# An RWKV time-mix stage: scans begin between two mixtures, GpSimd adds the mixtures and writes the initial states, six histories, a tile-wise head and another tail

## The chip, the cores and the metric

The kernel runs on the 8 NeuronCores of one Trainium2 chip; two cores share one element of the batch of 4. Each core runs the same program with its own data, and no core waits for another within it. The metric is the device time of the slowest core, in microseconds (us). Engines are named PE (TensorE, matmuls), DVE (VectorE), ACT (ScalarE), POOL (GpSimd) and SP (SyncE, which only issues DMAs here).

## The reference

Four layers follow one another: an RWKV block (time mixing, then channel mixing), a latent cross attention with an MLP, a grouped-query cross attention, and a gated cross attention. The change touches the RWKV block alone. Its time mixing, for x of 512 tokens by 512 channels in 32 heads of 16 channels, is:

```python
xa = _ln(x, ln1_w, ln1_b)
sx = shift(xa) - xa                      # the token before, state[:, 1] ahead of the first
t = jnp.tanh((xa + sx * maa_x) @ maa_w1).reshape(B, L, 5, -1)
m = jnp.einsum('blfd,fdc->blfc', t, maa_w2)     # five mixtures w, k, v, r, g
xw, xk, xv, xr, xg = (xa + sx * (maa_j + m_j) for each j)
w = exp(-exp(time_decay + jnp.tanh(xw @ decay_w1) @ decay_w2))
r, k, v, g = xr @ Wr.T, xk @ Wk.T, xv @ Wv.T, silu(xg @ Wg.T)
def step(s, inp):                        # s: 16 x 16 per head
    a = k_l[..., :, None] * v_l[..., None, :]
    out = jnp.einsum('bhs,bhst->bht', r_l, faaaa * a + s)
    return a + w_l[..., None] * s, out
y = groupnorm_per_head(outs) * gn_w + gn_b
x = x + y * g @ Wo.T
```

Channel mixing begins with another layer norm over x (`ln2`), a token shift and three projections.

## The kernel before

`time_mix` (lines 148 to 668) is the first stage; `channel_mix` follows behind a barrier of all engines (line 93). Inside a stage each engine has its own program, in the order in which its lines are written; engines meet only at semaphores. Nothing reorders them, so an instruction that waits holds back all that is written behind it on its engine.

**Head.** SP loads x in four token tiles, eight small tensors (`small`), the mixing weights and the projection weights. DVE takes the moments of each token tile, ACT the root, DVE normalizes all tiles (`xn`, L579). PE waits for all of `small` and for `xn`, then turns the 16 blocks of 128x128, channel tile by channel tile (L418); ACT copies each turned channel tile to `xaT` (L334), DVE makes the token shift `sx` and `xxx`.

**Mixtures.** For each of the five mixtures PE makes four products (L437), DVE multiplies by `sx` (L605, into two buffers `tmp`), POOL adds `xaT` (L300). For r DVE does both (L596, L600). The projections (L450) follow: v, the decay w, k, and then r, all for the first channel tile, before the loop begins. v is split into three bfloat16 parts and brought by 12 DMAs of SP into `vstack` (L289).

**Scans.** The state has 16 x 16 numbers per head; 128 channels by 16 values of the second index make 16 steps per channel tile (`ct`), 64 steps n in all (`NS`), with m = n mod 16. At each step PE spreads one row of v over its head's partitions (`spread_v`, L503, three PSUM banks, the next may start when scan n-3 is done), DVE multiplies it by k (`update`, L615) and scans along the 512 tokens (`scan`, L625) into one of `NH` = 4 histories; ACT writes the initial state into the history's first column (`put_s0`, L376), POOL multiplies the history by r (L315, eight buffers `rs`), and PE gathers four such products at a time into `yacc` (`gather_batch`, L514), `GATHER_LAG` = 7 steps behind. The scan n waits for the POOL product n-4. Beside the steps PE makes the next channel tile's projections one quarter per step (`beside`), the head sums for the group norm of the last channel tile (L465), and DVE works its output up (`own_token`, `scale`, `gate`).

`own_token(ct-1)` (L633, L637) reads `yacc` at m = 5 and frees it; the gather of the new channel tile is the first to need it free, at m = 7.

**Tail.** After the last scan, PE makes the product with `Wo` (`output`, L548) in four token tiles, each over four channel tiles, and DVE adds it to x (L668). `channel_mix` then loads three small tensors, takes the moments of x, normalizes and turns it (L748).

## Time and profile before

| | us |
|---|---|
| median of 3 runs (lowest, highest) | 898.14 (892.39, 992.07) |
| the profiled execution's own time | 891.33 |
| its span on the slowest core (core 2) | 889.5 |
| spans of the eight cores | 879.4 to 889.5 |
| `time_mix`, to the block start of `channel_mix` on core 2 | 213.7 |
| of it, the first to the last scan's start | 66.1 to 194.5 |

The span is the time from the first to the last instruction of one core; the device time of the same execution is 1.8 us more. The profile shows the slowest core. The granted clock is the share of full speed that TensorE was given, 1.00 for 2.4 GHz and 0.50 for 1.2 GHz. Idle time is put down to the instruction that seems to have ended it; a wait for two things is put down to one of them.

### The profile page before, as it was taken

How to read it: one execution, taken by the hardware profiler on the slowest of the kernel's cores; microseconds unless marked ns; L12 is line 12 of the kernel's file. 1: busy time of each engine (PE TensorE's matmuls, PEld its weight loads, DVE VectorE, ACT ScalarE, POOL GpSimd, SP SyncE). 2: the span in 40 equal slices, each digit the busy share in tenths (PEclk: the TensorE clock that was granted, in tenths of full speed). 3: DMA queues.
4: the chain of work that ended last, by engine and by line, in shares of the span. 5: the costliest groups of instructions: out<-in, count | busy, mean ns of one | idle time of the engine just before them, and what ended most of it. 6: DMA issues, size and time to landing. Idle time of an engine off the chain costs nothing. (4 is left out here: it accounts for less than half of the span.)

```text
span 889.5 us, 11980 instructions; the slowest of 8 cores (879.4 to 889.5 us)
## 1 busy us (share of the span) xinstructions
PE 785.1 (88%) x4276; PEld 427.0 (48%) x4280; DVE 540.5 (61%) x1026; ACT 385.8 (43%) x708; POOL 194.5 (22%) x259
## 2 busy tenths in 40 slices
PE   4996897776999999999995999669999989998997
PEld 2342232223444454566662764446666645545663
DVE  4349898884433432688861004439999946427882
ACT  3122143223201120498882310229899943215882
POOL 0536675650000030121100000611130000102310
PEclk9999899868999999999998899969999999999999
DMA  8300000002902061376701981930230001235640
GB/s 238 118 17 18 0 18 19 0 0 69 314 4 94 1 136 31 66 150 134 149 2 41 321 295 36 257 82 13 37 49 2 1 1 55 57 62 118 140 99 24
DMA packets 20249, 72.68 MB, mean 82 GB/s; under 512 B 6528, under 2 KB 9728, under 8 KB 14432
## 3 DMA queue, kind: packets, MB, share of 16 engines
q0 software_dynamic: 6656, 29.37, 16.5%
q1 hardware_dynamic: 13536, 42.55, 15.6%
q8 instruction: 35, 0.57, 0.3%
q14 instruction: 22, 0.18, 0.1%
HBM read 40.45 MB, written 0.52 MB: 46 GB/s over the span
## 5 line engine op out<-in xcount | busy, mean ns | idle before, releaser
L1452 DVE CUSTOM_DVE_ANT_0 a2x_probs<-a2x_score,a2x_mask_add 128x1024 f32<-128x1024 f32 x64 | 78.0, 1219 | 18.4 <-PE a2x_score L1277 16.7
L1169 ACT ACTIVATE a2x_probs<-a2x_probs,a2x_least 128x1024 f32<-128x1024 f32 x64 | 73.5, 1148 | 29.4 <-DVE a2x_least L1452 29.3
L625 DVE TENSOR_TENSOR_SCAN tm_hist<-tm_wT,tm_state_s,tm_vspread 128x512 f32<-128x512 f32 x64 | 81.4, 1272 | 0.0
L1291 PE MATMUL a2x_turn<-a_ident,a2x_probs 128*128 128x128 f32 x512 | 71.5, 282 | 1.0 <-ACT a_early L1028 0.7
L1291 PEld LDWEIGHTS a2x_turn<-a_ident,a2x_probs 128*128 128x128 f32 x512 | 55.5, 142 | 26.0 <-issue 24.0
L1169 ACT ACTIVATE a1x_probs<-a1x_probs,a1x_least 128x1536 f32<-128x1536 f32 x32 | 50.2, 1568 | 35.6 <-DVE a1x_least L1459 35.6
L1291 PE MATMUL a1x_turn<-a_ident,a1x_probs 128*128 128x128 f32 x384 | 59.7, 279 | 3.7 <-DVE a_early L1030 2.7
L1291 PEld LDWEIGHTS a1x_turn<-a_ident,a1x_probs 128*128 128x128 f32 x384 | 42.5, 140 | 26.1 <-issue 20.2
L615 DVE TENSOR_TENSOR tm_vspread<-tm_vspread,tm_kT 128x512 f32<-128x512 f32 x64 | 43.5, 680 | 12.4 <-PE tm_vspread L503 12.2
L1030 DVE COPY a_early<-a2x_turn 128x512 f32<-128x512 f32 x64 | 44.0, 687 | 5.5 <-PE a2x_turn L1291 5.5
L315 POOL TENSOR_TENSOR tm_sx<-tm_rT,tm_hist 128x512 f32<-128x512 f32 x32 | 40.9, 1280 | 26.8 <-DVE tm_hist L625 25.0
L1277 PE MATMUL a1x_score<-a1x_k_stack,a1x_q_stack 128*128 128x512 f32 x96 | 45.1, 480 | 1.3 <-DVE a1x_v L1436 1.0
L1028 ACT ACTIVATE a_early<-a1x_turn 128x512 f32<-128x512 f32 x64 | 38.0, 597 | 18.9 <-PE a1x_turn L1291 18.2
L1102 POOL DMA_DIRECT2D a1x_k_stack<-a1x_k_part x32 | 15.8, 508 | 136.6 <-PE a1x_score L1277 88.3
L1169 ACT ACTIVATE a3x_probs<-a3x_probs,a3x_least 128x1024 f32<-128x1024 f32 x32 | 36.5, 1142 | 21.0 <-DVE a3x_least L1452 21.0
L315 POOL TENSOR_TENSOR tm_xn<-tm_rT,tm_hist 128x512 f32<-128x512 f32 x32 | 41.4, 1295 | 18.6 <-DVE tm_hist L625 18.6
L1277 PE MATMUL a2x_score<-a2x_k_stack,a2x_q_stack 64*128 64x512 f32 x128 | 29.5, 464 | 16.8 <-DMA a2x_q_stack<-a2x_q_part 15.1
L1452 DVE CUSTOM_DVE_ANT_0 a3x_probs<-a3x_score,a3x_mask_add 128x1024 f32<-128x1024 f32 x32 | 39.1, 1223 | 8.0 <-PE a3x_score L1277 7.9
L503 PE MATMUL tm_vspread<-tm_vstack,tm_spread 96*128 96x512 bf16 x64 | 26.2, 415 | 19.7 <-DVE tm_hist L625 19.5
L1452 DVE CUSTOM_DVE_ANT_0 a1x_probs<-a1x_score,a1x_mask_add 128x512 f32<-128x512 f32 x64 | 41.4, 684 | 1.2 <-PE a1x_score L1277 1.2
L1028 ACT ACTIVATE a_early<-a2x_turn 128x512 f32<-128x512 f32 x64 | 38.1, 595 | 7.3 <-PE a2x_turn L1291 7.0
L1291 PE MATMUL a3x_turn<-a_ident,a3x_probs 128*128 128x128 f32 x256 | 39.5, 279 | 1.5 <-DVE a3x_v L1438 1.0
(297 smaller groups left out, 1487.3 us busy)
## 6 DMA issues: line engine op xcount, KB each, us to landing
a1x_k_stack<-a1x_k_part POOLq DMA_DIRECT2D x32, 384.0 KB, 7.0
mlp_w<-in_mlp_w SPq DMA_DIRECT2D x8, 1024.0 KB, 17.1
a3x_k_stack<-a3x_k_part POOLq DMA_DIRECT2D x32, 256.0 KB, 4.6
a_early<-in_ctxT SPq DMA_DIRECT2D x2, 2048.0 KB, 23.3
a_early<-in_a_wq SPq DMA_DIRECT2D x3, 1024.0 KB, 22.6
x_all<-in_a_wo SPq DMA_DIRECT2D x3, 1024.0 KB, 6.0
a_early<-in_a_wk SPq DMA_DIRECT2D x2, 1024.0 KB, 18.6
a_early<-in_a_wv SPq DMA_DIRECT2D x2, 1024.0 KB, 23.5
```

Source lines behind the costliest of these rows:

```text
L315: nc.gpsimd.tensor_tensor(rs[n % NR], rT[:, ct, :], hist[n % NH][:, 0:T], ALU.mult).then_inc(rs_ready, 1)
L503: nc.tensor.matmul(vspread_banks[n % NV][:], spread[0:96, jj, :], vstack[ct % 2][:, g, :], start=True, stop=True).then_inc(vspread_full[n ...
L615: nc.vector.tensor_tensor(vspread_banks[n % NV][:], vspread_banks[n % NV][:], kT[:, ct, :], ALU.mult).then_inc(kv_made, 1)
L625: nc.vector.tensor_tensor_scan(hist[n % NH][:, 1:T + 1], wT[:, ct, :], vspread_banks[n % NV][:], state_s[:, ct, j:j + 1], ALU.mult, ALU.ad ...
L1028: nc.scalar.activation(dst, src, ACT.Copy).then_inc(turn_p.frees((n, c)), 1)
L1030: nc.vector.tensor_copy(dst, src).then_inc(turn_p.frees((n, c)), 1)
L1102: pool.dma_start(k_stack[at % NKS][to:to + HD], k_part[part][rows:rows + HD, h:h + KW, :]).then_inc(k_stacked[at % NKS], DMA)
L1169: nc.scalar.activation(prob[n % NSM][:], prob[n % NSM][:], ACT.Exp, scale=-1.0, bias=least[:, n % NSM, at:at + 1], accum_out=den[:, n:n + ...
L1277: last = nc.tensor.matmul(score.bank((n, piece))[:, lo:lo + 512], q_stack[g % NSTACK][rows, h, qs], k_stack[at % NKS][rows, h % KW, ks], s ...
L1291: last = nc.tensor.transpose(turn_p.bank((n, c))[:, i * P:(i + 1) * P], prob[n % NSM][:, kt * P:(kt + 1) * P], ident[:])
L1452: nc.vector.tensor_tensor_reduce(out=prob[n % NSM][:, lo:hi], in0=score.bank((n, c))[:, 0:hi - lo], in1=add, scale=S_SCALE, scalar=3e38, o ...
```

## The change

- **Start of the scans.** PE spreads the first row of v after the projection of k, then makes the mixture r, spreads the second, makes the mixture g, spreads the third, and projects r. DVE makes `update(0)`, the four products of r and one of g, then the first scan; three of g stand between the first scans. POOL adds `xaT` in all five mixtures.
- **POOL in the loop** writes the initial states (`put_s0`, a copy of 128x1, one step ahead) and makes the products r times k at m = 10 of their own channel tile, formerly at m = 13 of the one before.
- **Six histories** for four; the scan n waits for product n-6. The gathers lag 8 steps, `own_token` is at m = 4.
- **Projections beside the steps** begin at m = 3 for the second channel tile; the parts of v are subtracted on PE (`leave`) at m = 8 and 10 there, at 5 and 7 for the others.
- **Head.** Moments, root and normalization go by token tile; PE turns blocks token tile by token tile, and so each channel tile is complete only in the last four of 16 blocks. `yacc` serves as the fourth bank.
- **Tail.** For two token tiles the first two channel tiles of the `Wo` product are made at m = 8 and 13 of the last channel tile (`early_sum`), kept by ACT and added by POOL. DVE adds and takes the moments for `channel_mix` tile by tile. Two small activations stand where the function tables change.

```diff
...
-    NH, NR, NV = 4, 8, 3
-    GATHER_LAG = 7
+    NH, NR, NV = 6, 8, 3
+    GATHER_LAG = 8
...
-        G_KEPT = {(2, 0): 0, (3, 0): 1, (3, 5): 2, (3, 9): 3}
+        FIRST_AT = {0: 3, 1: 0, 2: 0}
+        LEAVE_AT = {(ct, at + 5 + 2 * part): part for ct, at in FIRST_AT.items() for part in range(2)}
+        SUM_AT = {8: 0, 13: 1}
+        G_KEPT = {0: (), 1: (), 2: (0,), 3: (1, 2, 3)}
...
-            if ct + 1 < CT and m in (0, 4, 8):
-                items.append(("vkr"[m // 4], ct + 1))
+            if ct in FIRST_AT and m - FIRST_AT[ct] in (0, 4, 8):
+                items.append(("vkr"[(m - FIRST_AT[ct]) // 4], ct + 1))
...
+            if ct == CT - 1 and m in SUM_AT:
+                items.append(("sum", SUM_AT[m]))
...
+        turned_x = place.ring("turned_x", vspread_banks + [yacc_bank], list(range(CT)))
...
-                if f == 3:
-                    continue
...
-            r_times_k(0)
+            def put_s0(n):
+                ct, j, g, jj = step_of(n)
+                if n >= NH:
+                    pool.wait_ge(rs_ready, n - NH + 1)
+                nc.gpsimd.tensor_copy(hist[n % NH][:, 0:1], state_s[:, ct, j:j + 1]).then_inc(s0_put, 1)
+
+            def add_sum(tt):
+                pool.wait_ge(*work.drained(("sum", tt)))
+                nc.gpsimd.tensor_tensor(x_all[:, tt, :], product_sum[:, tt, :], x_all[:, tt, :], ALU.add
+                                        ).then_inc(sum_added, 1)
+
+            pool.wait_ge(small_loaded, DMA * len(small))
+            put_s0(0)
             for n in range(NS):
                 ct, j, g, jj = step_of(n)
+                if n + 1 < NS:
+                    put_s0(n + 1)
                 pool.wait_ge(scan_done, n + 1)
                 pool.wait_ge(s0_put, n + 1)
+                if n % HD_TM == 0:
+                    pool.wait_ge(*work.drained(("r", ct)))
                 if n >= NR:
                     pool.wait_ge(y_read, (n - NR) // NG_J + 1)
                 nc.gpsimd.tensor_tensor(rs[n % NR], rT[:, ct, :], hist[n % NH][:, 0:T], ALU.mult).then_inc(rs_ready, 1)
-                if n % HD_TM == 13 and ct + 1 < CT:
-                    r_times_k(ct + 1)
+                if n % HD_TM == 10:
+                    r_times_k(ct)
+                if n == NS - 5:
+                    add_sum(0)
+            add_sum(1)
...
-            for n in range(NS):
-                ct, m = divmod(n, HD_TM)
-                put_s0(n)
+            for ct in range(CT):
+                for g in G_KEPT[ct]:
+                    keep("g", g)
                 if ct + 1 < CT:
-                    if m in (5, 6, 7):
-                        part_v(ct + 1, m - 5)
-                    if m == 9:
-                        keep("k", ct + 1)
-                    if m == 13:
-                        keep("r", ct + 1)
-                if (ct, m) in G_KEPT:
-                    keep("g", G_KEPT[ct, m])
-                if ct and m == 11:
+                    for part in range(3):
+                        part_v(ct + 1, part)
+                    keep("k", ct + 1)
+                else:
+                    keep_sum(0)
+                if ct:
                     square(ct - 1)
-                if ct and m == 13:
+                if ct + 1 < CT:
+                    keep("r", ct + 1)
+                else:
+                    keep_sum(1)
+                if ct:
                     deviation(ct - 1)
+            nc.scalar.activation(eps_log[:], eps[:], ACT.Ln)
...
+            nc.scalar.activation(eps_root[:], eps[:], ACT.Sqrt)
...
+            for tt in range(TT):
+                pe.wait_ge(xn_ready, tt + 1)
+                for ct in range(CT):
                     last = nc.tensor.transpose(turned_x.bank(ct)[:, tt * P:(tt + 1) * P],
                                                xn[:, tt, ct * P:(ct + 1) * P], ident[:])
-                last.then_inc(turned_x.fills(ct), 1)
+                    if tt == TT - 1:
+                        last.then_inc(turned_x.fills(ct), 1)
...
-            mixing_of(3)
-            mixing_of(4)
-            project("r", 0)
...
+            def early_sum(tt):
+
+                pe.wait_ge(w_loaded["Wo"], DMA)
+                pe.wait_ge(yg_ready, 2)
+                pe.wait_ge(*work.empty(("sum", tt)))
+                for ct in range(2):
+                    last = nc.tensor.matmul(work.bank(("sum", tt))[:], yg[:, ct, tt * P:(tt + 1) * P], weights["Wo"][:, ct, :],
+                                            start=ct == 0, stop=ct == 1)
+                last.then_inc(work.fills(("sum", tt)), 1)
+
             for n in range(NS):
                 ct, m = divmod(n, HD_TM)
                 spread_v(n)
+                if n == 0:
+                    mixing_of(3)
+                if n == 1:
+                    mixing_of(4)
+                if n == 2:
+                    project("r", 0)
...
+                if (ct, m) in LEAVE_AT:
+                    leave(ct + 1, LEAVE_AT[ct, m])
...
+                    first = 2 if tt < 2 else 0
+                    if ct == first and tt < 3:
...
             own_key(CT - 1)
-            pe.wait_ge(w_loaded["Wo"], DMA)
-            output(0)
+            gather_batch(NS // NG_J - 2)
+            output(0, [3])
+            output(1, [3])
             gather_batch(NS // NG_J - 1)
-            output(1, [0])
+            output(2, [0])
             centred(CT - 1)
-            output(1, [1])
+            output(2, [1])
             variances(CT - 1)
-            output(1, [2, 3])
-            output(2)
+            output(0, [2])
+            output(1, [2])
+            output(2, [2, 3])
             output(3)
...
+            moments_of(0)
+            for tt in range(1, TT):
+                moments_of(tt)
+                normalize(tt - 1)
+            normalize(TT - 1)
 
...
             update(0)
+            for ct in range(CT):
+                shift(3, ct)
+            shift(4, 0)
...
                 scan(n)
-                if ct and m == 5:
+                if n == 0:
+                    shift(4, 1)
+                    shift(4, 2)
+                if n == 1:
+                    shift(4, 3)
+                if ct and m == 4:
                     own_token(ct - 1)
                 if ct and m == 14:
...
-            gate(CT - 2)
+                if ct == CT - 1 and m == 15:
+                    gate(CT - 2)
...
             for tt in range(TT):
                 dve.wait_ge(*o_ring[tt].filled(("o", tt)))
-                nc.vector.tensor_tensor(x_all[:, tt, :], o_ring[tt].bank(("o", tt))[:], x_all[:, tt, :], ALU.add)
+                if tt < 2:
+                    dve.wait_ge(sum_added, tt + 1)
+                nc.vector.tensor_tensor(x_all[:, tt, :], o_ring[tt].bank(("o", tt))[:], x_all[:, tt, :], ALU.add
+                                        ).then_inc(x_summed, 1)
+                dve.wait_ge(x_summed, tt + 1)
+                nc.vector.bn_stats(stats[:, tt, :], x_all[:, tt, :]).then_inc(x_step, 1)
+            for tt in range(TT):
+                dve.wait_ge(x_step, tt + 1)
+                nc.vector.bn_aggr(moments[:, tt, :], stats[:, tt, :])
...
-            act.wait_ge(ln_step, 2 * TT)
-            nc.scalar.activation(deviation_x[:], mv[:, :, 1], ACT.Sqrt, bias=eps[:]).then_inc(deviation_ready, 1)
+            act.wait_ge(eps_ready, 1)
+            nc.scalar.activation(deviation_x[:], moments[:, :, 1], ACT.Sqrt, bias=eps[:]).then_inc(deviation_ready, 1)
...
-            nc.vector.memset(eps[:], EPS)
-            for tt in range(TT):
-                nc.vector.bn_stats(stats[:, tt, :], x_all[:, tt, :]).then_inc(ln_step, 1)
-            for tt in range(TT):
-                dve.wait_ge(ln_step, tt + 1)
-                nc.vector.bn_aggr(mv[:, tt, :], stats[:, tt, :]).then_inc(ln_step, 1)
+            nc.vector.memset(eps[:], EPS).then_inc(eps_ready, 1)
...
```

**Where VectorE begins to scan.** VectorE's rows around the first scans. `tm_mixed_r` and `tm_tmp` are products of a mixture with `sx`, `tm_vspread` is an update, `tm_hist` a scan. Before:

```order
L596 SCALAR_TENSOR_TENSOR tm_mixed_r<-tm_work,tm_columns,tm_sx 128x512
L600 TENSOR_TENSOR tm_mixed_r<-tm_mixed_r,tm_xaT 128x512
L605 SCALAR_TENSOR_TENSOR tm_tmp<-tm_work,tm_columns,tm_sx 128x512 x4
L615 TENSOR_TENSOR tm_vspread<-tm_vspread,tm_kT 128x512 x2
L625 SCALAR_TENSOR_TENSOR tm_hist<-tm_wT,tm_state_s,tm_vspread 128x512
L615 TENSOR_TENSOR tm_vspread<-tm_vspread,tm_kT 128x512
L625 SCALAR_TENSOR_TENSOR tm_hist<-tm_wT,tm_state_s,tm_vspread 128x512
```

Now:

```order
L656 TENSOR_TENSOR tm_vspread<-tm_vspread,tm_kT 128x512
L643 SCALAR_TENSOR_TENSOR tm_tmp<-tm_work,tm_columns,tm_sx 128x512 x5
L656 TENSOR_TENSOR tm_vspread<-tm_vspread,tm_kT 128x512
L666 SCALAR_TENSOR_TENSOR tm_hist<-tm_wT,tm_state_s,tm_vspread 128x512
L643 SCALAR_TENSOR_TENSOR tm_tmp<-tm_work,tm_columns,tm_sx 128x512 x2
L656 TENSOR_TENSOR tm_vspread<-tm_vspread,tm_kT 128x512
L666 SCALAR_TENSOR_TENSOR tm_hist<-tm_wT,tm_state_s,tm_vspread 128x512
L643 SCALAR_TENSOR_TENSOR tm_tmp<-tm_work,tm_columns,tm_sx 128x512
L656 TENSOR_TENSOR tm_vspread<-tm_vspread,tm_kT 128x512
L666 SCALAR_TENSOR_TENSOR tm_hist<-tm_wT,tm_state_s,tm_vspread 128x512
```

The first update and the first two scans moved ahead of the last products; the four adds of r left VectorE.

**The end of TensorE's loop.** From the last spreads to the `centre` product of the last channel tile (`gather` into `tm_yacc`, `tm_bonus` is `own_key`, `tm_Wo` the output). Before:

```order
L503 MATMUL tm_vspread<-tm_vstack,tm_spread 128x512 x4
L514 MATMUL tm_yacc<-tm_xn,tm_gather 32x512 x4
L465 MATMUL tm_work<-tm_rk,tm_bonus 128x512
L548 MATMUL tm_vspread<-tm_Wo,tm_xaT 128x512 x3
L548 MATMUL tm_work<-tm_Wo,tm_xaT 128x512
L514 MATMUL tm_yacc<-tm_sx,tm_gather 32x512 x4
L548 MATMUL tm_vspread<-tm_Wo,tm_xaT 128x512
```

Now:

```order
L524 MATMUL tm_vspread<-tm_vstack,tm_spread 128x512
L555 MATMUL tm_work<-tm_Wo,tm_xaT 128x512 x2
L524 MATMUL tm_vspread<-tm_vstack,tm_spread 128x512 x2
L489 MATMUL tm_work<-tm_rk,tm_bonus 128x512
L537 MATMUL tm_yacc<-tm_xn,tm_gather 32x512 x4
L588 MATMUL tm_work<-tm_Wo,tm_xaT 128x512 x2
L537 MATMUL tm_yacc<-tm_sx,tm_gather 32x512 x4
L588 MATMUL tm_vspread<-tm_Wo,tm_xaT 128x512
L489 MATMUL tm_work<-tm_tanhd,tm_centre 128x512
```

Of the four output products ahead of the last gather two are left, two others now stand in the loop, and the gather before the last moved behind the loop.

## Rows read from the trace of the kernel before

**Rows 1.** All cores: span and mean granted clock.
```profile
core 2: 889.5 us, clock 0.955
```

**Rows 2.** Page, costliest groups: count | busy us, mean ns | idle before.
```profile
L625 DVE TENSOR_TENSOR_SCAN tm_hist<-tm_wT,tm_state_s,tm_vspread 128x512 f32<-128x512 f32 x64 | 81.4, 1272 | 0.0
```

**Rows 3.** Timeline: start us, duration us, engine, line, instruction, [idle <-releaser].
```profile
8.93 1.92 DVE L579 TENSOR_SCALAR tm_xn<-x_all,tm_mv,tm_rstd 128x512 f32<-128x512 f32 x4
...
10.95 3.55 PE L418 MATMUL tm_vspread<-tm_ident,tm_xn 128*128 128x128 f32 x16 [10.95 <-DVE tm_xn L579]
...
12.75 2.75 ACT L334 ACTIVATE tm_xaT<-tm_vspread,tm_columns 128x512 f32<-128x512 f32 x4
```

**Rows 4.** Timeline from the keys' projection to the third scan.
```profile
47.56 3.54 SPq L289 DMA_DIRECT2D tm_vstack<-tm_vlow  x4
...
51.56 3.60 PE L437 MATMUL tm_work<-tm_tanh,tm_maa_w 128*128 128x512 f32 x8
...
59.00 4.59 POOL L300 TENSOR_TENSOR tm_mixed_g<-tm_tmp,tm_xaT 128x512 f32<-128x512 f32 x4 [12.04 <-DVE tm_tmp L605]
...
59.07 5.10 PE L450 MATMUL tm_work<-tm_mixed_r,tm_Wr 128*128 128x512 f32 x8 [0.17 <-DVE tm_tmp L605]
...
61.24 0.75 DVE L605 SCALAR_TENSOR_TENSOR tm_tmp<-tm_work,tm_columns,tm_sx 128x512 f32<-128x512 f32 x1 [0.29 <-POOL tm_mixed_g L300]
...
69.65 1.27 DVE L625 TENSOR_TENSOR_SCAN tm_hist<-tm_wT,tm_state_s,tm_vspread 128x512 f32<-128x512 f32 x1
```

**Rows 5.** DMA issues, 40 to 60 us: count, KB, us to landing.
```profile
tm_vstack<-tm_vlow SPq DMA_DIRECT2D x4, 32.0 KB, 2.4
```

**Rows 6.** Timeline at the first channel-tile boundary.
```profile
103.27 1.27 DVE L625 TENSOR_TENSOR_SCAN tm_hist<-tm_wT,tm_state_s,tm_vspread 128x512 f32<-128x512 f32 x1
...
105.16 0.69 DVE L637 TENSOR_TENSOR tm_tanhd<-tm_yacc,tm_tanh 128x512 f32<-128x512 f32 x1
...
106.00 1.67 PE L514 MATMUL tm_yacc<-tm_xn,tm_gather 128*32 128x512 f32 x8 [2.78 <-POOL tm_sx L315]
...
107.59 2.08 PE L450 MATMUL tm_work<-tm_mixed_k,tm_Wk 128*128 128x512 f32 x2
...
110.24 0.70 DVE L615 TENSOR_TENSOR tm_vspread<-tm_vspread,tm_kT 128x512 f32<-128x512 f32 x1 [2.60 <-PE tm_vspread L503]
```

**Rows 7.** Waits of VectorE, 66:200: us in total, times, longest us.
```profile
DVE tm_vspread L615 <- PE tm_vspread L503: 9.8, 5, 2.8
```

**Rows 8.** Timeline of GpSimd in the scan loop.
```profile
192.26 1.27 POOL L315 TENSOR_TENSOR tm_sx<-tm_rT,tm_hist 128x512 f32<-128x512 f32 x1 [0.50 <-DVE tm_hist L625]
...
195.86 1.69 POOL L315 TENSOR_TENSOR tm_sx<-tm_rT,tm_hist 128x512 f32<-128x512 f32 x1 [0.56 <-DVE tm_hist L625]
```

**Rows 9.** Groups by shape, GpSimd: count | busy us, mean ns | idle before.
```profile
L1118 POOL MEMSET a1x_zero<- 128x1 f32 x1 | 0.1, 98 | 71.3 <-POOLq L93 71.3
```

**Rows 10.** One stretch: busy of PE, PEld, DVE, ACT, POOL; PEclk.
```profile
187.40:194.50 7.10, 4.64 (x12) 1.25 (x13) 7.10 (x9) 1.93 (x4) 4.28 (x4) 0.50 0.00 0
```

**Rows 11.** Timeline of the tail and the next stage.
```profile
198.44 1.06 PE L514 MATMUL tm_yacc<-tm_sx,tm_gather 128*32 128x512 f32 x8
...
206.91 0.75 DVE L647 SCALAR_TENSOR_TENSOR tm_xaT<-tm_tmp,tm_columns,tm_mixed_w 128x512 f32<-128x512 f32 x1
...
209.37 0.69 DVE L668 TENSOR_TENSOR x_all<-tm_vspread,x_all 128x512 f32<-128x512 f32 x1 [1.71 <-PE tm_vspread L548]
...
213.78 2.47 DVE L773 BATCH_NORM_STATS2 cm_stats<-x_all 128x6 f32<-128x512 f32 x4
...
217.12 1.92 DVE L781 TENSOR_SCALAR cm_xn<-x_all,cm_mv,cm_rstd 128x512 f32<-128x512 f32 x4
...
219.10 1.57 PEld L748 LDWEIGHTS cm_turned_x<-cm_ident,cm_xn 128*128 128x128 f32 x8 [8.03 <-DMA cm_is_half<-in_cm_is_half]
```

**Rows 12.** The same timeline on core 0.
```profile
213.31 2.48 DVE L773 BATCH_NORM_STATS2 cm_stats<-x_all 128x6 f32<-128x512 f32 x4
...
216.30 0.19 ACT L726 ACTIVATE cm_xcT<-cm_columns 128x4 f32<-128x4 f32 x1
```

More of the change, by code:

```diff
@@ L145, with time_mix @@
               "faaaa", "state_x")
-def time_mix(nc, x_in, x_all, w, constants):
+def time_mix(nc, x_in, x_all, moments, w, constants):
     DM, DD = 32, 64
@@ L667, in _, with channel_mix @@
                 dve.wait_ge(*o_ring[tt].filled(("o", tt)))
-                nc.vector.tensor_tensor(x_all[:, tt, :], o_ring[tt].bank(("o", tt))[:], x_all[:, tt, :], ALU.add)
+                if tt < 2:
[4 more added lines that the diff above has]
+                nc.vector.bn_stats(stats[:, tt, :], x_all[:, tt, :]).then_inc(x_step, 1)
+            for tt in range(TT):
+                dve.wait_ge(x_step, tt + 1)
+                nc.vector.bn_aggr(moments[:, tt, :], stats[:, tt, :])
 CM_COLUMNS = ("ln2_w", "ln2_b", "fmaa_k", "fmaa_r", "state_x")
-def channel_mix(nc, x_all, own, w, constants, prefetch):
+def channel_mix(nc, x_all, moments, own, w, constants, prefetch):
     EPS = 1e-5
@@ L1656, in network @@
             t, loaded, loads = inputs_of("a1", of_a1)
[L1657 removed]
+            channel_mix(nc, x_all, moments, own, lay["cm"], lay["const"], loads)
             attention(nc, "a1", x_all, own, y, t, loaded, lay["a1"], lay["a1"]["mask"])
```

102 lines of the change are left out of this document (42 added, 60 removed).

## The prediction

> **What bounds the kernel now.** I read the cores' spans first, then the page's costliest groups, then timelines of the one stage that the change touches, then the waits. The profiled execution took 891.33 us, 1.8 more than the span of its slowest core [rows 1], and 6.8 under the median of 898.14 (fastest run 892.39). All sums are made against the profiled execution on core 2.
>
> The scan loop fills most of the stage. 64 scans take 1.27 us each, with no idle time of their own [rows 2]. With update and scan overlapping a little, VectorE needs 1.77 us a step: GpSimd, which follows it product by product, works 1.27 us and idles 0.50 [rows 8]. So VectorE is the bound, and what the change can win is the time in which it does not scan: before the loop, and in waits. It waited 9.8 us in five waits, all for a spread row of v from TensorE, the longest 2.8 [rows 7]. One is 0.4 us at the loop's start, three are at the channel-tile boundaries (2.60 in the one shown, at 110.24), one late in the loop.
>
> How such a wait arises is in [rows 6]. TensorE goes into the first gather of a new channel tile early and stands 2.78 us, until 106.00. The row names a GpSimd product, but what it needs is `yacc`, which `own_token` on VectorE frees at 105.16 + 0.69 = 105.85. Behind the gather stand a quarter projection (2.08 us for one product of two passes, at the low clock that the stand left behind; 0.9 is its warm price) and then the next spread. VectorE runs dry although it had caused the delay itself.
>
> **Head.** Normalizing ended at 10.85, TensorE turned the 16 blocks from 10.95 in 3.55 us, 0.22 each, and ScalarE, busy with constants until then, took up the first channel tile at 12.75 [rows 3]. Normalizing by tile can end some 0.9 earlier, but TensorE also waits for the small tensors, which on this core came at the same time, so nothing is won. Turned token tile by token tile, the first channel tile is complete after 13 blocks, at 10.95 + 13 x 0.22 = 13.8, where it was ready ahead of ScalarE. **+1.0 us**, which everything up to the scans inherits. Bounds: 0, if the small tensors come much earlier than the last normalization, and +1.4.
>
> **Start of the scans.** Before, TensorE made the mixtures of r and g (3.60 us each) and the r projection (5.10, partly at a low clock) ahead of the loop, and the third scan began at 69.65 [rows 4]. Now the first spread follows k, at 51.56 + 1.0. It needs the twelve DMAs of v: the last issue ended at 51.10, each issue is about 0.6 long and lands 2.4 after it began [rows 4, 5], so 52.9 + 1.0 = 53.9, or 53.3 with a quick landing; I take 53.5. From there TensorE needs 0.4 + 3.6 + 0.4 + 3.6 + 0.4 + 3.6 + 0.4 = 12.4 until the fourth row is spread, the update follows at 66.1, the third scan at 66.7. VectorE and GpSimd have about as long a chain beside it: products of 0.75 that wait for GpSimd's adds (one with 0.29 of wait is in [rows 4]), adds of 4.59 / 4 = 1.15. Four adds of r went to GpSimd, which has nothing else there; that costs nothing unless GpSimd becomes the longer chain. GpSimd's first product waits for r and for the last add of g, some 67; the six histories let scans run on until 73. Third scan 66.7 for 69.65: **-3.0 us**, the head's loss included. Bounds: -4.4 (no head loss), -1.5 (r projection at 5.10 again).
>
> **Boundaries.** `own_token` is a step earlier, the gather a step later, so `yacc` is free when TensorE comes. TensorE's work per step (spread 0.4, a quarter projection 0.9, gather or head sum) then stays near 1.77, with 1.6 us of room before VectorE notices. The four long waits go: 9.8 less the 0.4 at the start, **-9.4 us**. Bounds: 0 and -10.2, as each wait also breaks an overlap.
>
> What is late next: the parts of the second channel tile's v. Their last subtraction moved from step 7 to 10. SP then issues 12 DMAs, some 8.5 us with landing, by scan 15, just when its spread is due; **+0.3** (0 to 2). In the last channel tile TensorE has little to do and its granted clock was 0.50, the 1.2 GHz level [rows 10], for 7 us. The two early sums are two products each there, 1.8 us warm and 4.2 at the low clock (2 x 2.08, [rows 6]), in steps with room for 3.4; ScalarE's deviation, which stands behind the second, can then come late for `scale`. Nothing at the full clock, up to 4.5 at the low one; the second sum lies where the clock was low, the first where it may still be high: **+1.5**.
>
> **GpSimd in the loop.** Each step gets a copy of 128x1. No row shows such a copy; the lowest neighbour is a fill of that size, 0.10, the highest a whole product, 1.27 [rows 8, 9]. I take 0.15, since it moves as little as the fill: within the 0.50 of idle time, so nothing. ScalarE's 64 small writes go away; it was never waited for in the loop.
>
> **Tail.** The last product ended at 195.86 + 1.69 = 197.55 [rows 8], but the last gather began at 198.44 [rows 11] behind four output products; with two it can begin at once, -0.8. In the last six steps GpSimd has two more operations of 1.27 (r times k, the first add), against about 0.3 of slack a step and a `scale` on VectorE: +0.4. From the last gate (ended 207.66) to the first add (209.37) were 1.71 us. VectorE then added at TensorE's pace of 0.86 and ended at 209.37 + 3 x 0.86 + 0.69 = 212.6, and channel mix's first row is at 213.78; now add and moments make 1.4 a tile, 4 x 1.4 + 0.4 = 6.0, so it ends at 209.0 + 6.0 = 215.0, and the next block starts 2.3 later. There 2.47 + 0.4 of moments are gone ahead of normalizing (1.92), but on core 2 turning waited for the small tensors until 219.10, 5.3 after the block's start [rows 11]: +2.3 here. On core 0 they had come by 216.30, 3.0 after its first moments [rows 12], and the chain of normalizing is then the end: about -0.2. **+1.0** between these.
>
> **Sum.** 891.3 - 3.0 - 9.4 + 0.3 + 1.5 + 1.0 = 881.7 us. The profiled execution was 1 us under the fastest run, so I say **882 us**; its own range is 877 to 888 by these bounds, taken half together.
>
> **Rivals.**
> *Slower: the copies.* GpSimd has room for about 0.5 us a step: 1.89 on the average for VectorE with its extra work, less 1.27 and 0.1 for the other operations. If one copy costs x, the loop grows by 63 (x - 0.5): 0 at 0.5, the whole gain of 10 at 0.66, 48 at 1.27 (930). At 0.9 it is 907. For it: every one of the copies is an instruction with its own start. Against: the fill at 0.10. 7%.
> *The waits stay.* `own_token` also needs the previous tile's last gather, which moved to the very step (20) of `own_token`. TensorE runs nearly three steps ahead, and the products it gathers are older still; if it loses that lead, VectorE waits there, and -9.4 shrinks to about 0: 891. Chance 13%.
> *The low clock decides.* Both sums at the low clock and the deviation late, 3 us more: 885, or 888 with late DMAs of v. [rows 10] speak for it; against it, the stand of 2.8 us that went before the last low stretch is gone. 17%. The Trainium skill ("TensorE: Matmul & The Clock Gate", Part 1) says that the throttled state is the default and activity releases it; by that rule alone the sparse last channel tile would run at 1.2 GHz throughout, the time of this rival. [rows 10] agree with it.
> *More is won.* Full clock, quick small tensors, the broken overlaps: 881.7 - 1.5 - 1.2 - 0.8 - 1 = 877. 18%.
>
> **The numbers.** Forecast 45%, the four rivals as given. A difference of 2% is about what runs of this kernel can tell from none; 2% under the median is 880.2, which the forecast's lower half, the larger gain, and a run like the fastest one reach: faster 0.25, same 0.68, slower 0.07. The range of 8 in 10 goes from 874 (larger gain and its scatter) to 895 (waits stay, runs spread by 6).
>
> **What would show it.** Right: third scan near 66.7; scans 1.77 apart through m = 4 to 8; no wait for a spread over 0.5 before the last channel tile; last scan's start near 183 for 194.5; the copies under 0.2 us, GpSimd still idle in each step; ScalarE's first `xaT` near 13.8; channel mix's start about 2 later after the last scan. Wrong: GpSimd without idle time and VectorE waiting for its products; waits for `yacc` at m = 4; TensorE at 0.50 with VectorE waiting at m = 9 or 14. The time would be missed most by a copy dearer than 0.5 us.

## Result and profile after

The changed kernel took **884.54 us** (median of 8 runs, 880.55 to 962.03), beside 893.89 us for the kernel before in runs of the same session. The ratio is 0.989, 95% interval 0.986 to 0.993: 1.1% faster, within the 2% called "same". The forecast was 882 with a range of 874 to 895. In some executions the cores of one die show a lower granted clock and the time is some per cent longer; ratios here leave such runs out, medians do not, so where they disagree the ratio counts.

The profiled execution took 886.38 us. First the spans of its cores, with the granted clock, to be set beside [rows 1]:

```profile
core 0: 874.0 us, clock 0.974
core 1: 884.6 us, clock 0.964
core 2: 864.9 us, clock 0.978
...
core 7: 873.8 us, clock 0.971
```

The slowest core now stands 20 us above the fastest. One core's trace therefore does not tell what the change did. I read four instants on each of the eight cores and took their means:

| us, mean of eight cores | third scan | last scan | third to last | TensorE begins turning for channel mix |
|---|---|---|---|---|
| before | 69.8 | 194.0 | 124.2 | 218.8 |
| changed | 66.7 | 184.5 | 117.8 | 208.9 |

TensorE's turning for channel mix begins 9.9 us sooner in the mean; the rest of the program is unchanged (666.5 us before, 666.3 after, 660 to 671 on single cores). The scans cost what they did in [rows 2]:

```profile
L666 DVE TENSOR_TENSOR_SCAN tm_hist<-tm_wT,tm_state_s,tm_vspread 128x512 f32<-128x512 f32 x64 | 81.3, 1271 | 0.0
```

What changed are VectorE's waits for a spread row, 9.8 us in five in [rows 7]. In the same stretch after, on core 1 and then on core 2 (us in total, times, longest):

```profile
DVE tm_vspread L656 <- PE tm_vspread L524: 5.4, 4, 1.7
```
```profile
DVE tm_vspread L656 <- PE tm_vspread L524: 1.7, 1, 1.7
```

The boundary shown in [rows 6] looks so now (core 1, timeline: start, duration, engine, line, idle before):

```profile
102.86 0.69 DVE L678 TENSOR_TENSOR tm_tanhd<-tm_yacc,tm_tanh 128x512 f32<-128x512 f32 x1
...
105.40 0.39 PE L524 MATMUL tm_vspread<-tm_vstack,tm_spread 96*128 96x512 bf16 x1 [1.63 <-DVE tm_hist L666]
...
105.72 1.06 PE L537 MATMUL tm_yacc<-tm_xn,tm_gather 128*32 128x512 f32 x8
...
106.71 1.13 PE L474 MATMUL tm_work<-tm_mixed_r,tm_Wr 128*128 128x512 f32 x2
```

`yacc` is free at 103.55, two microseconds before the gather comes. TensorE still stands 1.63 us, but for a scan: VectorE spends 1.3 us on `own_token` in one piece. Here the clock held, 1.06 for the gather. At the next boundary of the same core the stand is the same and the clock is not:

```profile
136.36 0.61 PE L524 MATMUL tm_vspread<-tm_vstack,tm_spread 96*128 96x512 bf16 x1 [1.63 <-DVE tm_hist L666]
...
136.90 1.94 PE L537 MATMUL tm_yacc<-tm_xn,tm_gather 128*32 128x512 f32 x8
...
138.76 2.08 PE L474 MATMUL tm_work<-tm_mixed_r,tm_Wr 128*128 128x512 f32 x2
...
141.31 0.70 DVE L656 TENSOR_TENSOR tm_vspread<-tm_vspread,tm_kT 128x512 f32<-128x512 f32 x1 [1.46 <-PE tm_vspread L524]
```

Cores 1 and 4 have this and a wait of 0.60 behind it; the other six do not. Two more waits remain. Near 93, five cores wait 1.1 to 2.0 us. In the last channel tile, six wait 1.6 to 1.7. Core 1 shows both:

```profile
88.11 0.59 PE L524 MATMUL tm_vspread<-tm_vstack,tm_spread 96*128 96x512 bf16 x1 [1.69 <-DMA tm_vstack<-tm_vlow]
...
88.63 1.94 PE L537 MATMUL tm_yacc<-tm_xn,tm_gather 128*32 128x512 f32 x8
...
90.49 2.08 PE L474 MATMUL tm_work<-tm_mixed_v,tm_Wv 128*128 128x512 f32 x2
...
93.03 0.70 DVE L656 TENSOR_TENSOR tm_vspread<-tm_vspread,tm_kT 128x512 f32<-128x512 f32 x1 [1.75 <-PE tm_vspread L524]
...
169.60 0.61 PE L524 MATMUL tm_vspread<-tm_vstack,tm_spread 96*128 96x512 bf16 x1 [1.84 <-DVE tm_hist L666]
...
170.13 1.94 PE L537 MATMUL tm_yacc<-tm_xn,tm_gather 128*32 128x512 f32 x8
...
172.00 2.44 PE L555 MATMUL tm_work<-tm_Wo,tm_xaT 128*128 128x512 f32 x4
...
174.69 0.70 DVE L656 TENSOR_TENSOR tm_vspread<-tm_vspread,tm_kT 128x512 f32<-128x512 f32 x1 [1.62 <-PE tm_vspread L524]
```

All have one pattern: TensorE stands, the granted clock falls to its lower level (on some cores only within the gather, 1.64 in the last tile of core 2), and a projection or sum behind the gather makes the next row late. The stands at 105.40, 136.36 and 169.60 are one and the same thing at the three boundaries: the spread waits for a scan that stands behind `own_token`. The gather that lags 8 steps falls into this step of TensorE, and so does the first early sum.

GpSimd follows as in [rows 8], with a copy ahead of each product and idle time left (core 1):

```profile
137.60 0.18 POOL L317 COPY tm_hist<-tm_state_s 128x1 f32<-128x1 f32 x1
...
138.15 1.27 POOL L336 TENSOR_TENSOR tm_sx<-tm_rT,tm_hist 128x512 f32<-128x512 f32 x1 [0.37 <-DVE tm_hist L666]
```

The tail of core 1, against [rows 11]; its last scan began at 187.75:

```profile
191.02 1.07 PE L537 MATMUL tm_yacc<-tm_sx,tm_gather 128*32 128x512 f32 x8 [1.08 <-POOL tm_sx L336]
...
199.39 0.75 DVE L688 SCALAR_TENSOR_TENSOR tm_xaT<-tm_tmp,tm_columns,tm_mixed_w 128x512 f32<-128x512 f32 x1
...
201.36 0.69 DVE L720 TENSOR_TENSOR x_all<-tm_vspread,x_all 128x512 f32<-128x512 f32 x1 [1.22 <-PE tm_vspread L588]
...
208.19 0.06 DVE L827 MEMSET cm_eps<- 128x1 f32 x1 [1.18 <-PEq L93]
...
213.30 1.97 PE L804 MATMUL cm_turned_x<-cm_ident,cm_xn 128*128 128x128 f32 x8 [9.40 <-DMA cm_is_half<-in_cm_is_half]
```

The last gather begins 3.3 us behind the last scan (4.1 before in the mean, 3.9 on core 2), the first addition 1.2 behind the last gate (1.7 before). Channel mix begins 20.5 behind the last scan in the mean (19.4 before), and turning 2.7 to 5.1 behind that start, by when the small tensors came. Before it was 5.35 on every core, where moments and normalizing end.

### The profile page after: what moved, and what is told of

It reads as the page before. It is cut to its first block and busy times, and to the rows that moved or that the text cites. A ratio compares the mean times of both kernels' runs of the same rounds, so it can differ in the third digit from the quotient of the medians.

```text
span 884.6 us, 12004 instructions; the slowest of 8 cores (864.9 to 884.6 us)
## 1 busy us (share of the span) xinstructions
PE 781.0 (88%) x4280; PEld 427.3 (48%) x4280; DVE 538.3 (61%) x1025; ACT 379.6 (43%) x651; POOL 209.2 (24%) x329
```

## Experiments

Each kernel was timed against the kernel before. The three columns on the right are means of the eight cores in us, as above. The theory: stands of TensorE (time in which it waits and does nothing), and the low clock behind some, set how far VectorE runs without waiting; the change won by removing the stands for `yacc`. Rivals: six histories and GpSimd's part did it, or later stages level it out.

| kernel | median us | ratio to before (95%) | third scan | third to last | turning |
|---|---|---|---|---|---|
| changed | 884.54 | 0.989 (0.986-0.993) | 66.7 | 117.8 | 208.9 |
| b_boundary | 884.73 | 0.990 (0.989-0.992) | 70.5 | 116.3 | 211.5 |
| a_no_boundary | 892.32 | 0.998 (0.997-1.000) | 67.0 | 126.4 | 217.7 |
| a_head | 884.93 | 0.990 (0.988-0.992) | 66.2 | 118.7 | 209.3 |
| a_leave | 883.44 | 0.989 (0.988-0.990) | 67.1 | 117.9 | 209.5 |
| a_split | 884.12 | 0.987 (0.982-0.991) | 68.0 | 116.2 | 209.2 |
| a_half | 883.71 | 0.987 (0.983-0.990) | 67.2 | 117.0 | 208.2 |
| a_combo | 891.29 | 0.984 (0.980-0.987) | 66.5 | 115.8 | 206.6 |
| a_start | 887.63 | 0.992 (0.988-0.995) | 69.6 | 118.3 | 212.3 |
| a_flow | 879.38 | 0.984 (0.980-0.989) | 65.8 | 115.0 | 205.5 |
| a_flow_head | 878.99 | 0.984 (0.979-0.989) | 64.8 | 115.3 | 204.7 |
| a_no_sum | 884.62 | 0.989 (0.984-0.993) | 67.0 | 116.7 | 209.3 |
| a_copies | 888.51 | 0.995 (0.992-0.997) | 67.1 | 118.4 | 212.5 |

**The boundaries alone, on the kernel before (b_boundary).**

```diff
-    GATHER_LAG = 7
+    GATHER_LAG = 8
-                if ct and m == 5:
+                if ct and m == 4:
                     own_token(ct - 1)
```

With the lag the gather before the last also moves behind the loop.

> The kernel before with one part of the change alone: the gather one step later (GATHER_LAG 8) and own_token after scan 4 of a channel tile instead of 5. My theory (the long waits at the channel-tile boundaries are caused by TensorE standing before the gather for yacc): the waits for a spread row of v fall from 10.8 to 12.4 us a core to under 4, the last scan begins 7 to 9 us earlier than in the kernel before on every core, ratio 0.990 to 0.992. Rival (the gain of the first stage came from GpSimd's side, that is from six histories and from the initial states written there): waits stay at 10 us or more, ratio 1.000.

As fast as the whole change. Third to last scan is 7.9 us shorter. VectorE's waits for a spread row fell from 10.8 to 12.4 us a core to 3.6 to 5.3; two cores stay over the 4 expected. The four long ones are gone; two smaller ones are new. One of 0.7 to 1.5 us near 95 is on all eight cores, 1.1 in the mean (core 0):

```profile
88.12 0.47 PE L503 MATMUL tm_vspread<-tm_vstack,tm_spread 96*128 96x512 bf16 x1 [1.38 <-DVE tm_hist L626]
...
89.89 0.61 PE L503 MATMUL tm_vspread<-tm_vstack,tm_spread 96*128 96x512 bf16 x1 [1.30 <-DVE tm_hist L626]
...
90.42 1.94 PE L514 MATMUL tm_yacc<-tm_xn,tm_gather 128*32 128x512 f32 x8
...
92.29 2.08 PE L450 MATMUL tm_work<-tm_mixed_v,tm_Wv 128*128 128x512 f32 x2
...
94.83 0.70 DVE L616 TENSOR_TENSOR tm_vspread<-tm_vspread,tm_kT 128x512 f32<-128x512 f32 x1 [1.46 <-PE tm_vspread L503]
```

With a lag of 8 a gather falls into the first step of the second channel tile, beside the first quarter of v's projection and behind steps in which TensorE has only a spread. The parts of v are here where they were in the kernel before. The other new wait, 0.8 to 0.9 near 145, is on three cores.

**The boundaries taken back from the changed kernel (a_no_boundary).** The same lines the other way round.

> The changed kernel with that part alone taken back (lag 7, own_token after scan 5). My theory: the three waits of about 2.6 us at the boundaries are back, the last scan begins 6 to 9 us later than in the changed kernel, 1.007 to 1.010 times its time. Rival (six histories or GpSimd's copies made the gain): no wait comes back, ratio to the changed kernel 1.000. If both kernels of this pair show it, the term of the boundaries is additive.

0.9% over the changed kernel, third to last scan 8.6 longer. Not all of it is the boundaries: six cores also wait 1.3 to 2.1 us near 77, which the changed kernel does not (why is not shown), while the wait near 93 is gone on all eight. On core 0 the wait is back behind a stand for `yacc`, larger than in [rows 6]:

```profile
103.95 0.69 DVE L677 TENSOR_TENSOR tm_tanhd<-tm_yacc,tm_tanh 128x512 f32<-128x512 f32 x1
...
104.79 1.93 PE L537 MATMUL tm_yacc<-tm_xn,tm_gather 128*32 128x512 f32 x8 [2.77 <-POOL tm_sx L336]
106.66 2.08 PE L474 MATMUL tm_work<-tm_mixed_k,tm_Wk 128*128 128x512 f32 x2
...
109.62 0.70 DVE L655 TENSOR_TENSOR tm_vspread<-tm_vspread,tm_kT 128x512 f32<-128x512 f32 x1 [3.19 <-PE tm_vspread L524]
```

The rival of the histories falls in both directions: four of them with the gain, six without it.

**The start taken back (a_start).** Mixtures and projection stand ahead of the first spread again, and the shifts ahead of the first update.

```diff
             project("k", 0)
+            mixing_of(3)
+            mixing_of(4)
+            project("r", 0)
```

> The changed kernel with the start of the scans taken back: TensorE makes the mixtures of r and g and the r projection ahead of the first spread, VectorE shifts them ahead of the first update (GpSimd still adds all mixtures). By the term of my sum (-3.0 for the start, -4.0 without the head's loss) the third scan begins 3 to 4 us later, near 70.5, and the last one 3 us later in the mean; ratio to the changed kernel 1.003. Rival (what is won at the start is lost again within the first channel tile, as TensorE has the same work to do by then): third scan later by 3, last scan later by under 1, ratio 1.000 to 1.001. The kernel before with the boundaries alone changed, at 884.7 us against 884.5, speaks for this rival or for a gain that the slowest core does not have.

0.2% over the changed kernel, 3 us by the medians (the two intervals overlap); third scan 3.0 later, last one 3.4, turning 3.5. The gain of the start is kept to the turning; the rival falls.

**Head (a_head).** All blocks of a channel tile one after another, after the last normalization.

```diff
-            for tt in range(TT):
-                pe.wait_ge(xn_ready, tt + 1)
-                for ct in range(CT):
+            pe.wait_ge(xn_ready, TT)
+            for ct in range(CT):
+                for tt in range(TT):
```

> The changed kernel, the 16 blocks turned channel tile by channel tile again, all after the last normalization. My theory (turning by token tile makes ScalarE take the first channel tile up 1.0 us later and everything inherits it): the first xaT begins near 13.0 instead of 14.0, with no idle time before it, and the third scan 0.7 to 1.0 earlier than the changed kernel's mean of 66.7; ratio to the changed kernel 0.999. Rival (the loss of 1.0 is made up before the scans, since TensorE and the loading of the weights set the start): the third scan stays at 66.7 within 0.3.

ScalarE's first `xaT` began at 13.2 in the mean for 14.0, the first scan at 59.6 for 60.8, the third only 0.4 earlier. Two cores waited 1.3 us for the fourth spread and three 1.5 to 3.2 (two with 1.3 in the changed kernel); the time is the same. By this run alone the head could be made up before the third scan.

**The parts of v a step earlier (a_leave).**

```diff
-        LEAVE_AT = {(ct, at + 5 + 2 * part): part for ct, at in FIRST_AT.items() for part in range(2)}
+        LEAVE_AT = {(ct, at + (5 if ct else 4) + 2 * part): part for ct, at in FIRST_AT.items() for part in range(2)}
```

> The changed kernel, in the first channel tile both subtractions of the parts of v one step earlier (after steps 7 and 9 of TensorE instead of 8 and 10), so that the 12 transfers of the second channel tile's parts start about 1.8 us earlier. Theory one (TensorE's stand of 1.7 us at 88.1 for those transfers causes the wait of 1.1 to 2.0 us that VectorE has near 93 on five of eight cores): that wait goes, the last scan begins about 1 us earlier in the mean of the cores, ratio to the changed kernel 0.999. Rival (ScalarE's part is not ready one step earlier, so that TensorE only stands at the subtraction instead of at the spread): the wait near 93 stays or moves to 85 to 90, no gain.

The wait near 93 fell from 1.1 us in the mean of the cores to 0.7 and did not go. TensorE now stood 1.38 us for a scan in the tile's last step, where it had only a spread row; on core 5 gather and quarter behind that were again 1.94 and 2.08. So the late transfers are one part of this wait; the empty step and the gather behind it, as in b_boundary, are the other.

**`own_token` in two pieces (a_split).** Its product is now `own_value`, the addition stays.

```diff
+                if ct and m == 2:
+                    own_value(ct - 1)
                 if ct and m == 4:
                     own_token(ct - 1)
```

> The changed kernel with own_token in two pieces: its product with v after scan 2 of a channel tile, its addition after scan 4, where both stood after scan 4. Nothing is added or removed. My theory (the 1.3 us in one piece makes TensorE stand 1.6 to 1.8 us before the next spread, and on some cores the granted clock falls to 0.50 behind that stand, so that gather and projection quarter take 1.94 and 2.08 us and VectorE then waits 1.46 and 0.60 near 141 and 143): the stand falls to about 1.1 us, the waits near 141 and 143 are gone on all cores, the latest core's last scan begins 1.5 to 2 us earlier than the 187.7 of the changed kernel, ratio to the changed kernel 0.998 or a little less. Rival (the clock falls there for another reason, as the stand is the same on a core that keeps its clock): the waits stay on two or more cores, ratio 1.000.

The waits near 141 and 143 are gone on all cores, third to last scan is 1.6 shorter. One trace alone would not show the former, since from kernel to kernel one to four cores have this wait. But it is on 19 of 64 cores in the eight kernels with `GATHER_LAG` 8 and `own_token` in one piece, and on 2 of 32 in the four with two pieces (0.8 and 0.9). The stand at this place, on core 0:

```profile
137.04 0.39 PE L524 MATMUL tm_vspread<-tm_vstack,tm_spread 96*128 96x512 bf16 x1 [0.90 <-DVE tm_hist L666]
...
137.36 1.06 PE L537 MATMUL tm_yacc<-tm_xn,tm_gather 128*32 128x512 f32 x8
```

The wait in the last tile fell as well: three cores with 0.5 to 0.7 in place of six with 1.6 to 1.7, in the mean 1.3 to 0.2. The expectation does not name it, but the stand of 1.84 ahead of it is that of `own_token` too, at the third boundary, and this is the larger part of what the edit won; near 93 the wait rose from 1.1 to 1.4. The third scan came 1.4 later, with waits of 1.3 to 3.2 us on four cores at the fourth spread, in a part that the edit does not touch. The confidence interval overlaps the changed kernel's.

**Early sums in halves (a_half).**

```diff
-        SUM_AT = {8: 0, 13: 1}
+        SUM_AT = {8: 0, 12: 1}
+                if ct == CT - 1 and m - 1 in SUM_AT:
+                    early_sum(SUM_AT[m - 1], (1,))
```

> The changed kernel with each early sum in two halves: its first product at steps 8 and 12, its second at steps 9 and 13, where both stood at 8 and at 13. My theory (the wait of 1.6 to 1.7 us near 170 to 175 on seven of eight cores is gather and both products in one step, 1.94 + 2.44 at the low clock): with one product in that step the wait falls to at most 0.5 us, last scan 1 us earlier in the mean, ratio to the changed kernel 0.999. Rival (the low clock lasts longer than one step, so what is moved to step 9 is late there): the same wait, a step later. Rival two: at step 12 the added product meets a gather and makes a wait there.

The wait became 0.8 to 0.9 on seven cores, about half, not under 0.5. No wait at step 12.

**No early sums (a_no_sum).** `SUM_AT = {}`, and the products at the end.

> The changed kernel without the early sums: all output products of the first two channel tiles come at the end, as in the kernel before (addition and moments still tile by tile). By the trace the early sums cost a wait of 1.6 to 1.7 us near 170 on six cores, and give back 0.7 us at the last gather (3.3 us behind the last scan instead of 3.9) and 0.5 at the first addition (1.2 us behind the last gate instead of 1.7). My theory: the wait near 170 goes or falls below 0.5, though a stand of TensorE before step 5 stays and the gather still runs at the low clock; the last scan begins 1 us earlier in the mean; from it to the start of channel mix 21.5 us instead of 20.4; in sum no difference, ratio to the changed kernel 1.000. Rival (without the early sums TensorE runs dry and at 0.50 through the last tile, as before, and the waits of 1.5 us near 186 come back): ratio 1.001 to 1.002.

As my theory had it: no wait near 170 on any core, though the stand of 1.84 and the gather of 1.94 are there. With a_split this makes it two causes meeting: without the sum, or with a shorter stand, VectorE waits little or not at all. Later in this tile TensorE has less to do than with the sums and its clock falls (core 1, behind stands of 1.38 and 1.16; busy PE, PEld, DVE, ACT, POOL; PEclk), without a wait of VectorE:

```profile
178.00:182.00 4.00, 3.38 (x11) 0.90 (x11) 4.00 (x5) 0.00 (x0) 3.81 (x6) 0.50 0.00 0
```

From the last scan to channel mix 21.8 us for 20.5, turning 209.3 for 208.9: what the early sums cost in the loop they give back behind it.

**Four edits together (a_combo):** a_leave, a_split, a_half, and

```diff
                 if n == 2:
-                    project("r", 0)
+                    project("r", 0, [0, 1])
+                if n == 3:
+                    project("r", 0, [2, 3])
```

> The changed kernel with four edits together: own_token in two pieces, early sums in halves, the subtractions of v's parts one step earlier in the first channel tile, and the last half of the first r projection behind the fourth spread, so that this spread does not wait for all of it (3.6 us, 6.2 on a core at the low clock, with a wait of 1.3 to 3.2 us on VectorE). If the waits add up as the trace shows them, VectorE's waits for a spread row fall from 1.7 to 7.0 us a core to under 2, the third scan begins 1.5 us earlier (near 65.2), the last one near 181.5 on every core and the cores lie closer together than the 6 us of the changed kernel; the slowest core gains 4 to 5 us, ratio to the changed kernel 0.995. Rival (later stages level it out, as the slowest core is set by channel mix and attention): last scan as above, but ratio 0.998 to 1.000.

Last scan 2.2 earlier in the mean, not 3, and within 3.0 us across the cores, where it was 6.1. The third scan was hardly earlier (66.5), since on most cores something else than this spread set it; where VectorE had waited 1.3 to 3.2 it now waits 0.6 to 0.8 on four cores, on one of them 1.5 behind it. Later stages did not level it out: turning is 2.2 earlier, and the ratio is 0.6% under the changed kernel's, near the 0.5% expected, though the intervals overlap a little. On core 5 the clock fell at the second boundary all the same, behind a stand of only 0.90:

```profile
134.65 0.57 PE L524 MATMUL tm_vspread<-tm_vstack,tm_spread 96*128 96x512 bf16 x1 [0.90 <-DVE tm_hist L672]
...
135.16 1.94 PE L537 MATMUL tm_yacc<-tm_xn,tm_gather 128*32 128x512 f32 x8
...
138.94 0.70 DVE L662 TENSOR_TENSOR tm_vspread<-tm_vspread,tm_kT 128x512 f32<-128x512 f32 x1 [0.80 <-PE tm_vspread L524]
```

**The empty step filled (a_flow):** a_combo, and projections that run on across the tile's end.

```diff
-        FIRST_AT = {0: 3, 1: 0, 2: 0}
-        G_AT = {(1, 12): 0, (2, 12): 1, (3, 0): 2, (3, 4): 3}
+        FIRST_AT = {0: 3, 1: -1, 2: -1}
+        G_AT = {(1, 11): 0, (2, 11): 1, (3, 0): 2, (3, 4): 3}
```

> The four edits together as in the combined kernel, and the projections of the second and third channel tile moved a step earlier, so that the first quarter of v falls into the last step of the tile before, where TensorE had only a spread (the quarters of g that met it begin a step earlier too). My theory (TensorE's stand of 1.38 us in that step is what lets the granted clock fall on some cores, and gather and quarter behind it, 1.94 and 2.08 us, make VectorE wait 0.5 to 1.5 us near 92 on six of eight cores): the stand is gone and with it the wait near 92 on all cores, last scan near 181.5 in the mean instead of 182.3 and within 3 us across the cores; ratio to the combined kernel 0.999. Rival (any hole in TensorE's work moves to the next step and the clock falls there): a wait of the same size near 85 or 95.

The wait near 92 is gone on all eight cores. Core 0:

```profile
85.66 1.02 PE L476 MATMUL tm_work<-tm_mixed_v,tm_Wv 128*128 128x512 f32 x2
87.20 0.39 PE L526 MATMUL tm_vspread<-tm_vstack,tm_spread 96*128 96x512 bf16 x1 [0.52 <-DVE tm_hist L674]
87.52 1.06 PE L539 MATMUL tm_yacc<-tm_xn,tm_gather 128*32 128x512 f32 x8
88.52 1.12 PE L476 MATMUL tm_work<-tm_mixed_v,tm_Wv 128*128 128x512 f32 x2
```

The last scans lie between 179.9 and 182.0. Two cores wait 0.8 near 168, in the step of the first early sum. The rival, a hole and a wait next to it, falls.

**a_flow_head:** that kernel with the edit of a_head.

> The same kernel with the 16 blocks turned channel tile by channel tile after the last normalization, as in the kernel before. By the first test of this edit ScalarE takes up the first channel tile 1 us earlier and the first scan begins 1.2 us earlier, but the third only 0.4, because of stands at the low clock that differ from core to core. If the loss of the head is real, the mean of the cores is 0.5 to 1.2 us lower; if the rest of the start absorbs it, it is the same within 0.3.

Third scan 1.0 earlier, last scan 0.6, turning 0.7: with the stands out of the way the head's loss shows. 878.99 us, beside 893.03 for the kernel before; its ratio is 0.6% under the changed kernel's, an indirect comparison with overlapping intervals, but turning is 4.1 us earlier in the mean. It has the lowest ratio found; a_flow and a_combo are not told apart from it.

**Three more copies in each step (a_copies).**

```diff
+                    for i in range(3):
+                        nc.gpsimd.tensor_copy(idle_copy[:, i:i + 1], state_s[:, ct, j:j + 1])
```

> The changed kernel with three further copies of 128x1 (into a buffer that nothing reads) in each of GpSimd's steps, four in all. The trace has 0.18 us for one and 0.37 us of idle time a step. If a copy costs 0.18 and no more, a step needs 1.27 + 4 x 0.18 = 1.99 us against VectorE's 1.77 to 1.9, so GpSimd becomes the bound: 63 x 0.15 = 9 us for the mean step of 1.84, range 5 to 14, ratio to the changed kernel 1.010 (1.006 to 1.016). If a start of its own is hidden in the wait for the scan, the copies cost less than 0.18 each behind one another: ratio below 1.003. If each costs a further start that the 0.18 does not show, over 1.02.

0.5% over the changed kernel, below the range I gave. On core 2:

```profile
123.10 0.18 POOL L319 COPY tm_hist<-tm_state_s 128x1 f32<-128x1 f32 x1
123.22 0.42 POOL L323 COPY tm_idle_copy<-tm_state_s 128x1 f32<-128x1 f32 x3
123.59 1.27 POOL L342 TENSOR_TENSOR tm_sx<-tm_rT,tm_hist 128x512 f32<-128x512 f32 x1
124.80 0.19 POOL L319 COPY tm_hist<-tm_state_s 128x1 f32<-128x1 f32 x1
```

Copies follow one another 0.12 apart, their ends overlapping, so a step is 1.70, under VectorE's 1.77. Steps with a second operation (r times k, a sum) are not made up for, and the last product ends 4.75 us behind the last scan for about 3.2. The stage loses 3.6 us, 1.0 before the last scan and 2.6 behind it.

## Why the prediction held, step by step

- **Start, -3.0** (head's loss included): third scan 69.82 to 66.66 in the mean, -3.2; taken back, +3.0. Right, with single cores from 65.2 to 67.5 (68.2 to 72.3 before).
- **Head, +1.0** inside it: 0.9 at `xaT` by a_head (against the kernel before 14.0 for 12.6, 1.4), and 0.6 to 1.0 further on in a_flow_head. Right.
- **Boundaries, -9.4:** -7.9 alone and 8.6 taken back, between third and last scan. The mechanism is right and the term some 1 us too large. The four waits of 9.4 us did go, but in b_boundary 1.4 us of others came: 1.1 near 95, where the later gather meets the first quarter of v, and 0.3 near 145. The step that failed is "1.6 us of room before VectorE notices": that room is there at the full clock, not behind a stand for `own_token`, which gave cores 1 and 4 a wait of 1.46 and 0.60, 0.5 us in the mean. a_split took it away. "Scans 1.77 apart through m = 4 to 8" held, `own_token` aside, on all cores at the first boundary, on six at the second and on two at the third.
- **Parts of v, +0.3 (0 to 2):** 1.1 us in the mean of the cores, up to 2.0. Mis-sized, and put in the wrong place: I priced the transfers, but not that TensorE stands in the empty step ahead of the tile, nor that the gather moved into the step behind it. b_boundary has the same 1.1 with the transfers early, so most of this wait belongs to the term of the boundaries. a_leave took the late transfers away and left 0.7; a_flow filled the empty step too and left 0. My sign "no wait over 0.5 before the last channel tile" failed here.
- **Low clock and early sums, +1.5 (0 to 4.5):** 1.3 us in the mean (six cores with 1.6 to 1.7). The size is right, the place wrong. I laid it on the second sum and the deviation behind it; it was the first sum, which I called possibly warm, because it meets the stand behind `own_token` and the gather in one step. From 174 to 190 the clock is full on all eight cores, where [rows 10] ran low; two stretches of core 1 (busy PE, PEld, DVE, ACT, POOL; PEclk):

```profile
169.00:171.00 2.00, 1.40 (x7) 0.31 (x9) 2.00 (x3) 0.00 (x0) 1.38 (x2) 0.63 0.00 0
...
175.00:177.00 2.00, 1.10 (x5) 0.40 (x4) 2.00 (x3) 0.67 (x2) 0.34 (x1) 1.00 0.00 0
```

  The second has less work of TensorE than the first and the full clock. The rule weighed in the prediction, from the Trainium skill ("TensorE: Matmul & The Clock Gate", Part 1), taken as "sparse work runs throttled throughout", disagrees with this row (1.00) and agrees with the row of a_no_sum (0.50). Most low stretches in the changed kernel's loop come behind single stands of 1.6 to 2.0 us, and not behind each of them; in other kernels some come behind shorter ones, as the 0.90 in a_combo.
- **Copies, nothing:** 0.18 each, 0.37 idle left. Right. a_copies gives the price of the rival: four copies a step cost 3.6 us where the expectation had 9 (5 to 14), as 0.12 and not 0.18 is what each takes.
- **Tail, +1.0:** -0.4 from the last scan to turning (24.8 to 24.4), a wrong sign and just outside the bounds of -0.2 to +2.3. Channel mix starts 1.0 later where +1.9 stood (-0.8 + 0.4 + 2.3), and turning comes 1.45 sooner behind that, since the small tensors came early on more cores than I allowed for. The reading behind +2.3 was one-sided: on core 2 normalizing itself ended at 217.12 + 1.92 = 219.04, with the small tensors and not ahead of them, and on no core of the kernel before did turning begin later than that chain allowed.
- **Sum:** -9.9 in the stage for -9.6 predicted; it closed because terms that were too favourable (boundaries, parts of v) and one too severe (tail) cancelled, which is luck. Third to last scan, where -9.4 + 0.3 + 1.5 = -7.6 stood, gave -6.4. The median moved from 893.9 to 884.5, -9.4; it lies 2.5 over the forecast of 882, as the sum began at one low execution of 891.3.

One thing stays open in part. The boundaries alone are as fast as the whole change (0.990 to 0.989), although turning is 2.6 us later in the mean. The last scans of b_boundary lie within 2.8 us of each other, those of the changed kernel within 6.1, and its latest core begins its last scan at 188.1 against 187.8. The gain of the start is there, as a_start shows; what the slowest core gets of it, it pays elsewhere. Behind the third scan the two latest cores of the changed kernel, 1 and 4, wait 5.4 and 5.7 us for spread rows, and no core of b_boundary more than 2.4. That the cores with low-clock stands are also late later on (671.3 and 668.0 us behind the turn on cores 1 and 4, 660.1 on core 2, 670.4 on core 6, which kept its clock at 136) is not consistent enough to be called shown.

## What to carry over

Where an engine runs ahead of the one that bounds, look for what the bounding engine does in one piece and for steps in which the leader has nothing: the hole costs nothing by itself, what runs behind it does. Spread such pieces over steps before moving any work off the bounding engine. When a piece moves by a step, look at what else stands in the step that it moves to, in every tile. With eight cores in one time, read the spread of an instant across the cores as well as its mean: the slowest one keeps the time.

## Of the hardware, unexpected

- A stand of 1.63 us before the same instruction on one core was followed by the full clock at 105.4 (gather 1.06) and by the low one at 136.4 (1.94). With 0.90 in its place no core of a_split was late there, but one of a_combo was (gather 1.94, a wait of 0.80).
- Copies of 128x1 on GpSimd show 0.18 us and follow one another every 0.12.
